# Moving the last two edge-sum steps of the prologue past the first group's set-up in a fused graph layer

### Which function is being tuned?

```python
xn = _layernorm(x)
# graph convolution: D^-1/2 A D^-1/2 (xn W^T) + b, blended with xn
deg  = segment_sum(ones, dst);  dinv = rsqrt(max(deg, 1))
upd  = segment_sum((xn @ W.T)[src] * (dinv[src] * dinv[dst])[:, None], dst) + b
gnn  = a * xn + (1 - a) * upd
# linear attention over all nodes: q (LN(k)^T LN(v)) / N per head, then an MLP
qkv  = xn @ w_qkv + b_qkv;  kv = einsum('nd,ne->de', ln(k), ln(v)) / N
mix  = gelu((q @ kv + xn) @ w1 + b1) @ w2 + b2 + xn
x    = x + gnn + mix
# eight experts, weighted by a softmax
x    = x + _ffn(_layernorm(x))
```

### What was edited?

Three of the nine edge-sum halves that the prologue and the set-up hold go later in the program. `agg(3, 1)` leaves turn 27 of the kv loop for the place behind `project(0, 1)`. `agg(4, 0)` leaves the place behind the kv loop for that behind `x2_transpose(0, 0)`. `agg(4, 1)` leaves the place behind `project(0, 1)` for that behind `route(0)`. The taking out of tile 3 (`agg_low`, `agg_sum`) leaves turn 29 of the kv loop for t = 2 of the set-up, right ahead of what uses it. `one_hot(4, 0)` leaves turn 26 for the place that `one_hot(4, 1)` had, and that one goes behind `agg_cut(0, 3)`. The arithmetic is the same.

```diff
-UNIT_TURNS = {3: (0, 0), 7: (0, 1), 10: (1, 0), 14: (1, 1), 17: (2, 0), 20: (2, 1), 24: (3, 0), 27: (3, 1)}
-HOT_TURNS = {1: (0, 0), 2: (0, 1), 5: (1, 0), 9: (1, 1), 12: (2, 0), 16: (2, 1), 19: (3, 0), 22: (3, 1), 26: (4, 0)}
-EVAC_TURNS = {9: 0, 16: 1, 22: 2, 29: 3}
+UNIT_TURNS = {3: (0, 0), 7: (0, 1), 10: (1, 0), 14: (1, 1), 17: (2, 0), 20: (2, 1), 24: (3, 0)}
+HOT_TURNS = {1: (0, 0), 2: (0, 1), 5: (1, 0), 9: (1, 1), 12: (2, 0), 16: (2, 1), 19: (3, 0), 22: (3, 1)}
+EVAC_TURNS = {9: 0, 16: 1, 22: 2}
@@ ScalarE, set-up of group 0
                 norm(0, t)
                 if t == 2:
+                    agg_low(TG - 1)
                     agg_high(0, 3)
@@ VectorE, behind the attention matrix
             ins.then_inc(S["kvs_sb"], 1)
-            one_hot(TG, 1)
+            one_hot(TG, 0)
             dve.wait_ge(S["bn_sd"], 1)
@@ VectorE, set-up of group 0
                 scales(0, t)
                 if t == 2:
+                    agg_sum(TG - 1, ags[:, TG - 1, :])
                     agg_own(0, 3, ags[:, 3, :])
                     agg_cut(0, 3)
+                    one_hot(TG, 1)
                 for e in ((), (), (1,), (2, 3))[t]:
                     weights_low(e)
@@ TensorE, behind the kv loop
-            agg(TG, 0)
             pe.wait_ge(S["kvs_sb"], 1)
@@ TensorE, set-up of group 0
                 project(0, t)
                 if t == 1:
-                    agg(TG, 1)
+                    agg(TG - 1, 1)
                 if t < TG - 1:
                     agg_transpose(0, t + 1)
             for t in range(TG):
                 x2_transpose(0, t)
+                if t == 0:
+                    agg(TG, 0)
             layer1(0, 0)
             route(0)
+            agg(TG, 1)
```

### Where does the old version spend its time?

How to read it: one execution, slowest core, us unless ns; L and a number is a source line. 1 busy time by engine, 2 the same in 40 slices (tenths; PEclk the granted TensorE clock), 3 DMA queues, 4 the chain that set the end, 5 groups by cost and what they waited for, 6 DMA issues and landing times.

```text
span 863.9 us, 14048 instructions
## 1 busy us (share of the span) xinstructions
PE 778.2 (90%) x4518; PEld 698.5 (81%) x4518; DVE 522.9 (61%) x1148; ACT 425.2 (49%) x690; POOL 488.1 (57%) x492
## 2 busy tenths in 40 slices
PE   2645999966599999999999999999999999999996
PEld 1542777655489998999989998999899989987995
DVE  6987677756745665556455665666465655564453
ACT  3425333324656455555455455555555555554552
POOL 4116777763076777677577777776767766300000
PEclk9975999968699999999999999999999999999998
DMA  9906566656343334333433334333533333200000
GB/s 251 359 20 209 172 184 183 196 165 222 115 130 107 103 109 149 113 107 108 131 102 109 117 107 150 102 108 96 155 112 108 108 103 107 60 1 21 2 1 21
DMA packets 53563, 104.10 MB, mean 121 GB/s; under 512 B 13818, under 2 KB 36826, under 8 KB 53335
## 3 DMA queue, kind: packets, MB, share of 16 engines
q0 software_dynamic: 22624, 61.96, 25.1%
q1 hardware_dynamic: 29895, 36.20, 13.3%
q10 hardware_dynamic: 1008, 5.51, 1.8%
HBM read 87.55 MB, written 19.29 MB: 124 GB/s over the span
## 4 chain that ended last, share of the span: by engine, by line
PE 86%; DVE 8%; issue 2%; DMA 2%; ACT 2%; SPq 0%; DVEq 0%; ACTq 0%; PEldq 0%
PE bank L1311 12%; PE bank L1416 6%; PE bank L1417 6%; PE bank L1418 6%; PE bank L1384 6%; PE bank L1398 6%; PE bank L1385 5%; PE bank L1386 5%; PE bank L1404 5%; PE bank L1399 5%; PE bank L1289 2%; PE bank L1499 2%; PE bank L1290 2%; PE bank L1291 2%; PE bank L1475 2%
## 5 line engine op out<-in xcount | busy, mean ns | idle before, releaser
L436 POOL DMA_INDIRECT G<-table_d,win x448 | 465.6, 1039 | 206.3 <-issue 137.2
L594 ACT ACTIVATE t<-bank,bnbi,bnsc 128x448 f32<-128x448 f32 x224 | 156.3, 723 | 156.8 <-PE bank L1404 78.4
L1038 DVE TENSOR_TENSOR h<-t,h 128x896 fp32r<-128x896 f32 x112 | 121.8, 1092 | 176.0 <-ACT h L604 175.3
L604 ACT ACTIVATE h<-t 128x896 fp32r<-128x896 f32 x112 | 105.7, 950 | 67.9 <-PE bank L1418 67.7
L1416 PE MATMUL bank<-whi,h 128*112 128x256 f32 x448 | 129.6, 289 | 3.8 <-DVE acc L1136 3.8
L1417 PE MATMUL bank<-wlo,h 128*112 128x256 f32 x448 | 128.4, 287 | 0.0
L1418 PE MATMUL bank<-whi,h 128*112 128x256 f32 x448 | 128.3, 286 | 0.0
L1311 PE MATMUL bank<-G,oh 128*112 128x512 f16 x448 | 113.0, 396 | 0.2 <-DVE oh L902 0.2
L1311 PEld LDWEIGHTS bank<-G,oh 128*112 128x112 f16 x448 | 100.0, 283 | 3.4 <-issue 2.1
L1384 PE MATMUL bank<-x2T,whi 128*128 128x448 f32 x224 | 89.7, 401 | 0.9 <-DVE x2T L1072 0.9
L1136 DVE SCALAR_TENSOR_TENSOR acc<-bank,wn,acc 112x256 f32<-112x256 f32 x196 | 81.7, 477 | 8.7 <-PE bank L1418 8.7
(11 more groups left out here) (224 smaller groups left out, 1293.8 us busy)
## 6 DMA issues: line engine op xcount, KB each, us to landing
G<-table_d,win POOLq DMA_INDIRECT x448
xnT_d<-xT SPq DMA_DIRECT2D x28, 224.0 KB, 2.7
xg<-xnT_d SPq DMA_DIRECT2D x7, 896.0 KB, 5.5
wraw<-wffn_in ACTq DMA_DIRECT2D x7, 768.0 KB, 6.0
x_all<-x_in SPq DMA_DIRECT2D x4, 784.0 KB, 12.2
self_d<-xn SPq DMA_DIRECT2D x4, 784.0 KB, 11.9
xc_d<-x_in SPq DMA_DIRECT2D x1, 3136.0 KB, 19.0
bs<-xc_d SPq DMA_DIRECT2D x28, 112.0 KB, 2.1
```

The lines of the kernel that those rows point to most:

```text
L436: pool.indirect_dma_start(G[:, u, s, :], None, table_d, bass.IndirectOffsetOnAxis(ap=win[:, t, u * US + s, 0:1], axis=0),).then_inc(S[f"ga ...
L594: act.activation(buf[:, c, :], banks[c][:, 0:GN], ACT.Relu, bias=bnbi[:, l, e, c:c + 1], scale=bnsc[:, l, e, c:c + 1]).then_inc(S[name + " ...
L1038: dve.tensor_tensor(hi[:, 1, :, :], buf[:, :, :], hi[:, 0, :, :].bitcast(f32), ALU.subtract)\
```

### What were the times without the change?

| | |
|---|---|
| median of 3 runs | 865.78 us (865.66 to 866.82) |
| the profiled execution | 865.66 us, span 863.9 us |
| PE busy | 778.2 us (90%) |
| DVE, ACT, POOL busy | 522.9, 425.2, 488.1 us |
| 8 matmuls of `agg(3, 1)`, in the kv loop | 1.82 us on the chain, from 165.94 us |
| 8 matmuls of `agg(5, 0)`, where the clock is at half | 3.27 us on the chain, from 233.92 us |
| granted PE clock, 188 to 194 us and 214 to 224 us | 0.50 |
| granted PE clock, 249 to 340 us (the experts of group 0) | 0.98 |
| gathers of POOL in steady run | one every 1.26 us (0.96 us busy, 0.30 us issue) |

### What happened to the run time?

The edit cost 0.56% of the run time.

| | before | after |
|---|---|---|
| median of 18 runs each, on the same chips | 865.81 us | 870.22 us |
| lowest and highest | 862.01, 870.44 us | 867.09, 875.52 us |
| ratio | | 1.0056, 95% interval 1.0037 to 1.0075 |
| the profiled execution, span | 863.9 us | 869.1 us |
| start of the first attention product on PE | 178.45 us | 176.19 us |

The change made the kernel slower by 0.56%, some 4.4 us. These are lines of the profile's page after the change: the shares of the chain that ended last, and the two groups of the edge sum.

The account below looks back on a forecast made before the run. Bound by PE in the kv loop, a PE, ACT and DVE relay at its end and in group 0's set-up, then PE alone. -2.6 + 1.45 + 0.55 + 0.3 = -0.3 us, perhaps 0.5 more from the clock: 865.0 us, 863.0 to 867.4.

Parts of the forecast that it names:

- What leaves the kv loop: kv loop: 8 matmuls at 165.94 us (1.82 us) and tile 3's take-out at turn 29 (0.75) go, -2.6 us.
- What comes back with tile 3 in the set-up: Set-up of group 0: tile 3's copy and sum add about 1.45 us, the one-hot ahead of VectorE's weight work about 0.55.
- The first half of tile 4 in PE's idle time: Set-up of group 0: this half falls into 5.99 us of idle PE and is free.
- The second half behind the router: Falls into 3.60 us of idle PE behind the router, but that wait needs its result: +0.2 to +0.4 us.
- way to slower: Router's half at half clock, 3.27 us, delays the wait at 233.07 by 1.5 us; gathers 1 us late; about 868 us.
- still come in time, by about 1 us: POOL's gathers for the groups start later, yet the next halves come about 1 us before they are needed.
- The start: POOL's gathers for the groups start some 4 to 5 us later; POOL stood still 21.45 us before its first there.
- The pace: POOL's gathers for the groups: 1.26 us each.

### Why was the prediction wrong?

The forecast was 865.0 us, no change that matters, between 863.0 and 867.4 us; 870.22 us was measured. The main cause is one that it had looked at and judged to fit by about 1 us: **the gathers for the second half of tile 5 start late, POOL goes into the groups with one half ready and not two, and PE meets the end of the queue three times within 75 us.** With POOL alone held back to that start (233.35 us) and every other engine's program as before the change, the kernel took 871.57 us, against 865.88 us. With the 8 gathers of that half left out of the changed kernel, it took 866.62 us. With only the two halves of tile 4 moved and tile 3 left in the kv loop, it took 870.76 us.

- **What leaves the kv loop (forecast -2.6 us): right.** The first attention product started at 176.19 instead of 178.45 us, 2.26 us earlier, in a trace that was 0.4 us late before the change had any effect (156.63 and 156.23 us for the same half). Taking the first half of tile 4 from behind the kv loop gave nothing, as forecast: PE's wait there grew from 2.19 to 3.84 us.
- **What comes back with tile 3 in the set-up (forecast +1.45 and +0.55 us): right in kind, a little low.** By the x2 transposes the gain was gone (221.15 before, 221.24 us after), so it came to 2.35 us and not 2.0. Up to here the sum of the forecast held.
- **The first half of tile 4 in PE's idle time (forecast free): right for PE, wrong for the kernel.** It took 3.05 us out of a wait for DVE. But it frees a buffer of `G`: POOL's gathers of the first half of tile 5 started at 218.07 us instead of ahead of the set-up, and ran until 231.2 us.
- **The second half behind the router (forecast +0.2 to +0.4 us): wrong in size.** The clock fell although PE had no gap ahead of it; the 8 matmuls took 3.33 us and the wait behind them ended 1.96 us late. The prediction had this as its way to slower, with 1.5 us for it and gathers 1 us late for one half, about 868 us; the gathers were late three times. By itself the late step is not the loss: with that half put into PE's idle time the wait was back at its old length, and the kernel still took 869.10 us.
- **The gathers "still come in time, by about 1 us": the step that failed.** They came 0.81, 1.63 and 1.68 us too late, at 249, 284 and 307 us. Its terms were off. The start: the gathers that open the groups (first half of tile 6) were put 4 to 5 us later, and started at 245.93 instead of 237.95 us, 8.0 us later. The pace: it was taken from an undisturbed stretch, 1.26 us; the page before gives a mean of 1.04 us for a gather, to which 0.30 us of issue comes, 1.34 us, and the 8 of the second half of tile 5 took (245.63 - 233.22) / 8 = 1.55 us each. The way from the last gather to its use has no term: PE began 3.65 us after its end at 245.63 us.
- **That PE would meet this queue again and again: not in the prediction at all.** It looked at the next halves and not at the stretch behind them. There PE, before the change, began a half every (300.36 - 246.00) / 5 = 10.9 us, and after it POOL took (305.59 - 245.93) / 5 = 11.9 us to gather one. Before the change, POOL entered the groups two halves ahead; after it, one half. Later POOL does get its lead back, as it has some time to spare: in the 92 us from 520.67 to 612.61 us it waits 1.95 + 0.74 + 1.77 = 4.5 us for PE, and after the change it waits for PE again from 428.78 us on. But PE has none: in the 90 us from 430 to 520 us it is busy for all 90.00, so what it lost to the three waits it did not win back.

Two views of the clock and the port stand behind the sizes. The view of busy times by stretch after the change, in the columns length of the stretch, PE, weight loads, DVE, ACT, POOL, granted clock, share of the DMA engines, GB/s:

```profile
226.00:230.00 4.00, 4.00 (x31) 3.87 (x30) 1.10 (x2) 2.88 (x4) 3.11 (x3) 0.89 0.34 98
230.00:234.00 4.00, 2.95 (x8) 1.73 (x7) 1.80 (x8) 1.78 (x4) 1.94 (x2) 0.57 0.22 66
...
430.00:520.00 90.00, 90.00 (x550) 83.76 (x549) 53.74 (x116) 49.15 (x74) 68.05 (x63) 1.00 0.38 113
```

PE was busy without a gap from 223.09 us on, from 227.33 us with the small products of the router, and the granted clock went from 0.89 in the stretch from 226 to 230 us to 0.57 in the next, near its lower level (1.2 of 2.4 GHz). In the steady stretch 63 gathers took 68.05 us of POOL, 1.08 us each.

The slow gathers stand beside long operations of VectorE. This is its timeline after the change, at the time of the gather at 235.83 us, which took 2.51 us:

```profile
235.75 3.42 DVE L1033 TENSOR_TENSOR wlo<-wraw,whi 128x1536 fp32r<-128x1536 f32 x2
```

The same 3.42 us of weight subtractions at 232.71 us in the kernel with POOL held back stand beside gathers of 1.94 and 1.36 us, against 0.95 us undisturbed. The Trainium skill, in "SBUF — State Buffer", section "SBUF: two separate sides", says that GpSimd and VectorE share a pair of ports under an exclusive lock, and that whichever starts first holds it for its whole instruction; an operation of VectorE with two SBUF inputs takes part in this only against a GpSimd operation that reads SBUF. This trace agrees: the gathers that grew stand beside such operations, and a gather that started 0.02 us ahead of one (212.85 us) took its usual 0.95 us. No run moved the subtractions away from the gathers, so that they stretched the gathers is argued from these rows, and their share in the late start of tile 6 is not shown.

### What carries over to other kernels?

A step that moves into another engine's idle time is free only if nothing waits for what it releases: here 3.05 us of matmuls fitted into a gap, and held back a buffer for which a queue stood waiting. Before a producer is allowed to start later, set its pace beside that of its consumer in the stretch right behind: here 11.9 against 10.9 us a half. It caught up much later (428.78 us), when the consumer, which has no idle time to give, had already waited. A lead of two buffers, built up in a stretch where the producer idles, is worth more than it looks. Take the pace of such a queue from its mean (1.34 us a gather over the whole kernel) or, better, from the stretch in question (1.55 us for the 8 that came late), not from its best row (1.26 us).

### What did the runs show of the hardware that was not expected?

- The granted clock fell with PE busy all along. Behind 2.3 us of 8-column products of the router, 8 matmuls of 512 columns took 3.33 us, against 1.98 us at full clock (at 201.79 us of the same trace).
- A wait can cost more than its length. After 3.26 us of waiting (granted clock 0.93 from 280 to 284 us), the next 8 matmuls took 3.37 us (0.64 from 284 to 288 us); after waits of 1.6 us they took 2.06 us.
- Once in group 0, POOL stood for 2.3 us between two gathers with no engine named as the cause (2.28 us ahead of 273.17 us after the change, 2.30 us ahead of 272.09 us with POOL held back, 2.81 us before the change), and again later (2.22 us ahead of 431.95 us after the change). With a queue this full it counts; what it is stays open.
